# Shared feed-forward from the seventh head, its down product ahead of the last weighed values; initial fills on GpSimd, later parts of the prologue deferred

## What was changed

The fills of rows 96 and up of the query stacks (now as float words with the bit pattern of two ones) and of the key tiles move from VectorE to GpSimd. The preset transfers of counters are issued together and waited for afterwards. The masks for the sums, the count of each row and the bias product move into a part that runs after the first phase of layer 0. The first half of the first keys is loaded one phase earlier. The spare row of the key scratch is filled once more for layer 1, during the experts of layer 0. Router logits go to another bank and from head 8 to head 7; the shared feed-forward starts at head 7 instead of 9; its down product and its add stand ahead of the last weighed values and their add; the query projections stand one head later. GpSimd computes the row's inverse deviation ahead of the split of the keys.

```diff
@@ -447,24 +452,13 @@
             for d in range(DUMMIES // P):
                 for table in (*row_table, *side):
                     load(table[NTOK + d * P:NTOK + (d + 1) * P, :], blank, s["table_filled"])
-            sp.wait_ge(s["table_filled"], (NT + 1) * 32)
-            for l in range(2):
-                sp.dma_start(spare[:, 0:1], consts[0:1, 0:1]).then_inc(at[l]["k_spilled"], 16)
-                sp.wait_ge(at[l]["k_spilled"], 16)
-            for name in ("v_spilled", "q_spilled", "max_rows"):
-                sp.dma_start(spare[:, 0:1], consts[0:1, 0:1]).then_inc(common[name], 16)
-                sp.wait_ge(common[name], 16)
+            presets = (at[0]["k_spilled"], at[1]["k_spilled"], *(common[name] for name in ("v_spilled", "q_spilled", "max_rows")))
+            sp.wait_ge(s["consts_in"], 16)
+            for j, sem in enumerate(presets):
+                sp.dma_start(spare[:, NT + 2 + j:NT + 3 + j], consts[0:1, 0:1]).then_inc(sem, 16)
+            for sem in presets:
+                sp.wait_ge(sem, 16)
             sp.wait_ge(s["info_made"], 1)
-            for l in range(2):
-                if l:
-                    sp.wait_ge(s["table_filled"], (NT + 1) * 32 + 32)
-                past_rows = nc.s_assert_within(sp.snap(chunks(sp, l)[0] * B), B, B * NCH,
-                                               skip_runtime_bounds_check_because="chunks of all rows")
-                load(k_scratch[ds(past_rows, 1), :, :, 0:H // 2, :].rearrange("c a d h t -> (c a d) h t"),
-                     blank.bitcast(BF16).rearrange("p (h t) -> p h t", h=2)[0:4 * DH, 0:1, :].to_broadcast((4 * DH, H // 2, CH)),
-                     s["table_filled"])
-                load(key_scratch[ds(past_rows, 1), :, :].rearrange("c a t -> (c a) t"), blank.bitcast(BF16)[0:3, 0:CH],
-                     s["table_filled"])
 
             def rows(l):
                 z = at[l]
...
@@ -510,25 +504,23 @@
                     row_a, row_b, row_k, row_q, row_c = rows_of_phase(l, r)
                     if row_k is not None:
                         first = first_chunk(sp, row_k)
-                    if r == -1:
-                        if l == 0:
-                            sp.wait_ge(s["table_filled"], (NT + 1) * 32 + 64)
-                        wait_apart(sp, z["k_spilled"], K_SPILLS[l] + 16)
-                        keys_in(k_max, z["k_max_in"], 0, 0)
-                    if r == 0:
-                        keys_in(k_exp, z["k_exp_in"], 0, 0)
+                    if l == 0 and r == -1:
...
@@ -575,6 +567,11 @@
                             sp.dma_start(v_scratch[r + 2, ds(i, 1), :, :, :].rearrange("c p k n -> p (c k) n"),
                                          v_out[:, :, :, :].rearrange("p k h d -> p k (h d)")
                                          ).then_inc(z["v_spilled"], 16)
+                        if r == -2:
+                            wait_apart(sp, z["k_spilled"], K_SPILLS[l] + 16)
+                            keys_in(k_max, z["k_max_in"], 0, 0)
+                        if r == -1:
+                            keys_in(k_exp, z["k_exp_in"], 0, 0)
                         if row_a is not None:
                             wait_apart(sp, z["a_scores"], past("a_scores", u_a * UNITS + UNITS // 2 + 1))
                             if row_k is not None:
...
@@ -653,12 +650,22 @@
 
         @block.gpsimd
         def _(pool):
+            pool.memset(half[:, :], -0.5).then_inc(s["half_made"], 1)
             pool.memset(blank, 0.0).then_inc(s["tables_made"], 1)
-            pool.memset(half[:, :], -0.5).then_inc(s["half_made"], 1)
             pool.wait_ge(s["half_made"], 1)
-
+            for j, sem in enumerate((*added0, *ey_added)):
+                pool.dma_start(spare[:, j:j + 1], half[0:1, 0:1]).then_inc(sem, 16)
+            for j, q_ in enumerate(q_flat):
+                pool.wait_ge(s["tables_made"], 1 + j)
+                pool.memset(q_[ROW_NEG:P, :], TWO_ONES).then_inc(s["tables_made"], 1)
+            pool.wait_ge(s["consts_in"], 16)
+            for j, k_ in enumerate((k_max, k_exp)):
+                pool.wait_ge(s["tables_made"], 1 + QS + j)
+                pool.tensor_scalar(k_[ROW_NEG:P, :, :], blank[ROW_NEG:P, :].unsqueeze(1).to_broadcast((P - ROW_NEG, H, CH)),
+                                   0.0, consts[ROW_NEG:P, C_NEG + 2:C_NEG + 3], ALU.mult, ALU.add
+                                   ).then_inc(s["tables_made"], 1)
+            pool.wait_ge(s["tables_made"], 1 + QS + 2)
             for sem in (*added0, *ey_added):
-                pool.dma_start(spare[:, 1:2], half[0:1, 0:1]).then_inc(sem, 16)
                 pool.wait_ge(sem, 16)
             pool.wait_ge(s["table_filled"], (NT + 1) * 32)
             pool.wait_ge(s["info_made"], 1)
...
@@ -677,12 +684,12 @@
                             pool.wait_ge(z["front_var"], u_q + 1)
                             pool.tensor_tensor(rstd_front[:, :], var_front[:, :], half[:, :], ALU.pow
                                                ).then_inc(z["front_rstd"], 1)
-                        if row_k is not None:
-                            keys_split(r, i)
                         if row_c is not None:
                             u_c = in_all(pool, ahead, in_layer(pool, n, r - 1, i))
                             pool.wait_ge(z["var_ready"], u_c + 1)
                             pool.tensor_tensor(rstd[:, :], var[:, :], half[:, :], ALU.pow).then_inc(z["rstd_ready"], 1)
+                        if row_k is not None:
+                            keys_split(r, i)
 
                 def keys_split(r, i):
                     own = in_layer(pool, n, r + 2, i)
...
@@ -779,23 +786,25 @@
         def _(pe):
             pe.wait_ge(s["consts_made"], 1)
 
-            pe.wait_ge(s["active_made"], 3)
+            pe.wait_ge(s["active_made"], 2)
             pe.matmul(mm[0:1, 0:S // P], ones_f[:, 0:1], work[:, 2048:2048 + S // P], start=True, stop=True)
             pe.matmul(mm[0:1, 16:16 + B * NCH], work[0:B * NCH, 2064:2065], ident[0:B * NCH, 0:B * NCH],
                       start=True, stop=True).then_inc(s["active_ps"], 1)
-            pe.wait_ge(s["mask_made"], 1)
-            for t in range(TT):
-                for c in range(S // P):
-                    last = pe.matmul(mm[:, 512 + t:513 + t], mask01[:, c, t * P:(t + 1) * P], ones_b[:, 0:1],
-                                     start=(c == 0), stop=(c == S // P - 1))
-            last.then_inc(s["row_ps"], 1)
             pe.wait_ge(s["weights_in"], N_WEIGHTS * 16)
             pe.wait_ge(s["info_made"], 1)
-            pe.wait_ge(s["bv_spread"], 1)
-            for k in range(KD):
-                pe.matmul(yy[:, 0:D], xnT[:, 0, k * P:(k + 1) * P], wo[1][:, k, :], start=(k == 0), stop=False)
-            pe.matmul(yy[:, 0:D], ones_f[0:1, :], bo_row, start=False, stop=True).then_inc(s["bias_ps"], 1)
-            pe.wait_ge(s["bias_made"], 1)
+            pe.wait_ge(s["tables_made"], 1 + QS + 2)
+
+            def prologue_rest():
+                pe.wait_ge(s["mask_made"], 1)
+                for t in range(TT):
+                    for c in range(S // P):
+                        last = pe.matmul(yy[:, 512 + t:513 + t], mask01[:, c, t * P:(t + 1) * P], ones_b[:, 0:1],
+                                         start=(c == 0), stop=(c == S // P - 1))
+                last.then_inc(s["row_ps"], 1)
+                pe.wait_ge(s["bv_spread"], 1)
+                for k in range(KD):
+                    pe.matmul(yy[:, 0:D], xnT[:, 0, k * P:(k + 1) * P], wo[1][:, k, :], start=(k == 0), stop=False)
+                pe.matmul(yy[:, 0:D], ones_f[0:1, :], bo_row, start=False, stop=True).then_inc(s["bias_ps"], 1)
 
             def scores(l, r, n, ahead, first):
                 z = at[l]
...
@@ -896,8 +907,6 @@
                 def heads_transposed(u, own):
                     if l:
                         wait_apart(pe, s["y_added"], own + 1)
-                    else:
-                        wait_apart(pe, z["router_sub"], past("router_sub", u))
                     for t in range(TT):
                         pe.wait_ge(z["on_ready"], row_c * TT + TT)
                         for k in range(KD):
...
@@ -920,11 +929,20 @@
                             last = pe.transpose(t_xT[:, k, t * P:(t + 1) * P], xw[row_c % 2][:, t, k * P:(k + 1) * P], ident)
                         last.then_inc(z["xnT_ps"], 1)
 
+                def bank_free_of_row_before(u):
+                    done = own_a if row_a is not None else in_layer(pe, n, B)
+                    wait_apart(pe, z["mT_kept"], past("mT_kept", in_all(pe, ahead, done)))
+                    wait_apart(pe, z["pos_read"], past("pos_read", u))
+
                 def logits(u):
-                    pe.wait_ge(z["xnT_ready"], u * 2 + 2)
+                    if row_q is None:
+                        bank_free_of_row_before(u)
+                    else:
+                        pe.wait_ge(z["front_kept"], u_q * 2 + 2)
```

(136 more changed lines are left out.)

29 lines of the change are left out of this document (12 added, 17 removed).

## The computation

```python
x = x + L0_xattn(layernorm(x), ctx, ctx, wq, wk, wv, wo, mask)        # masked by -inf
x = x + L0_ffn(layernorm(x))       # 8 experts, top 2
x = x + L1_xattn(layernorm(x), ctx, ctx, mask, Wq, bq, ...)           # mask == 0 becomes -1e9
x = x + L1_ffn(layernorm(x))
# inside L1_ffn, h = tokens, 64 experts, top 8, capacity 128:
gu = h @ shared_gate_up_w                       # 256 -> 2 * 512
shared = silu(gu[:, :512]) * gu[:, 512:] @ shared_down_w
shared = shared * sigmoid(h @ shared_gate_w)
# routed: top 8 of softmax(h @ gate_w), rows scattered to expert slots, experts, weighed sum
out = routed + shared
```

## The kernel as it stood

| | |
|---|---|
| median of 3 runs | 1878.93 us (1877.37 to 1880.32) |
| profiled execution, time / span | 1880.36 us / 1878.5 us |
| PE matmul busy | 1388.5 us (74%) |
| DVE busy | 896.2 us (48%) |
| ACT busy | 653.4 us (35%) |
| POOL busy | 708.7 us (38%) |
| mean granted TensorE clock | 0.891 of full |

### Profiler output for the unedited kernel

How to read it: one execution, slowest core, us unless ns; L and a number is a source line. 1 busy time by engine, 2 the same in 40 slices (tenths; PEclk the granted TensorE clock), 3 DMA queues, 4 the chain that set the end, 5 groups by cost and what they waited for, 6 DMA issues and landing times. The chain is left out here.

```text
span 1878.5 us, 28866 instructions
## 1 busy us (share of the span) xinstructions
PE 1388.5 (74%) x7230; PEld 844.9 (45%) x7230; DVE 896.2 (48%) x2547; ACT 653.4 (35%) x1214; POOL 708.7 (38%) x638
## 2 busy tenths in 40 slices
PE   0368988998888378889545898988989788538850
PEld 0134544554443257777412445454454444337740
DVE  8265576667654323233225674565756643303320
ACT  0114434443435121112112564545646464103320
POOL 0010121231212364444311123654746347556671
PEclk9779999999989689999766999989989999769985
DMA  3344445354442466656544533735336331129978
GB/s 95 90 116 131 120 127 151 99 170 125 135 132 75 148 157 172 174 128 143 145 110 135 144 98 109 218 125 160 89 90 177 95 103 46 54 55 312 248 114 168
DMA packets 160668, 248.19 MB, mean 132 GB/s; under 512 B 25931, under 2 KB 127535, under 8 KB 156430
## 3 DMA queue, kind: packets, MB, share of 16 engines
q1 hardware_dynamic: 109630, 170.74, 30.9%
q0 software_dynamic: 38176, 47.72, 13.7%
q10 hardware_dynamic: 12720, 28.08, 4.1%
HBM read 148.14 MB, written 137.39 MB: 152 GB/s over the span
## 5 line engine op out<-in xcount | busy, mean ns | idle before, releaser
L714 POOL DMA_INDIRECT slot_rows<-xw_row,slots x320 | 315.6, 986 | 314.0 <-DVEq L1678 186.6
L1235 ACT ACTIVATE work<-yy 128x512 f32<-128x512 f32 x512 | 278.4, 595 | 422.8 <-PE yy L836 257.9
L1499 DVE TENSOR_REDUCE mxu<-sc 128x2 f32<-128x512 f32 x512 | 329.7, 687 | 192.6 <-PE sc L823 180.9
L823 PE MATMUL sc<-k_max,q_stack 96*128 96x256 bf16 (+1 forms) x1024 | 204.3, 296 | 63.4 <-DVE mxu L1499 40.1
L833 PE MATMUL yy<-q_stack,k_exp 102*128 102x512 bf16 x512 | 186.8, 403 | 18.9 <-ACT work L1235 8.7
L823 PEld LDWEIGHTS sc<-k_max,q_stack 96*128 96x128 bf16 (+1 forms) x1024 | 96.9, 104 | 172.6 <-DVE mxu L1499 84.3
L742 POOL DMA_INDIRECT row_table<-work,idx x72 | 111.7, 1551 | 132.3 <-DVE work L1736 118.5
L819 PE MATMUL sc<-fore,ident_b 128*128 x256 | 103.7, 405 | 58.1 <-DVE mxu L1499 38.8
L678 POOL TENSOR_TENSOR rstd_front<-var_front,half 128x4 f32<-128x4 f32 x16 | 21.5, 1342 | 314.4 <-DVE var_front L1419 314.4
L847 PE MATMUL mm<-work,v_now 128*32 128x512 f32 x1024 | 133.7, 605 | 2.0 <-DVE ot L1433 1.4
L1087 PE MATMUL sc<-work,fore 128*128 128x256 f32 x432 | 102.6, 392 | 2.7 <-issue 2.0
(11 more groups left out here) (252 smaller groups left out, 2333.1 us busy)
## 6 DMA issues: line engine op xcount, KB each, us to landing
q_stack<-q_scratch SPq DMA_DIRECT2D x96, 256.0 KB
k_max<-k_scratch SPq DMA_DIRECT2D x102, 128.0 KB, 3.4
k_exp<-k_scratch SPq DMA_DIRECT2D x102, 128.0 KB, 2.7
q_scratch<-fore SPq DMA_DIRECT2D x96, 128.0 KB
q_stack<-in_w SPq DMA_DIRECT2D x30, 384.0 KB, 5.3
slot_rows<-work ACTq DMA_DIRECT2D x8, 1284.0 KB, 6.2
work<-slot_rows SPq DMA_DIRECT2D x64, 160.5 KB, 3.8
work<-slot_rows SPq DMA_DIRECT2D x37, 265.0 KB, 3.2
```

The source lines that it names most:

```text
L714: pool.indirect_dma_start(out=slot_rows[l], out_offset=bass.IndirectOffsetOnAxis(ap=slots[b % 2][:, t, k:k + 1].bitcast(U32), axis=0), in_ ...
L823: last = pe.matmul(sc_a[v % 2][:, t, :], q_a[0:rows, h, columns], k_max[0:rows, h, :], start=bool(l), stop=bool(l) or t == 1)
L1235: act.activation(probs[:, h % RING, c, :], sc_b[c], ACT.Exp).then_inc(z["exp_done"], 1)
L1499: dve.tensor_reduce(mxu[:, 2 * (v % 2):2 * (v % 2) + 2, v // 2], sc_a[v % 2], AX.X, ALU.max).then_inc(z["a_read"], 1)
```

## Expected

It took the start to be bound by VectorE's constants, with GpSimd becoming the gate after the change. Terms 27 - 3 + 6 + 17 - 5 = 42 us saved gave 1,837 us, range 1,820 to 1,856.

## Measured

The edit saved 3.8% of the run time.

| | before | after |
|---|---|---|
| median of 4 runs each | 1878.15 us (1871.26 to 1880.32) | 1808.14 us (1801.93 to 1815.11) |
| ratio | | 0.9615, 95% interval 0.9575 to 0.9656 |
| span of the profiled execution | 1878.5 us | 1811.4 us |
| PE matmul busy | 1388.5 us | 1372.0 us |
| DVE / ACT / POOL busy | 896.2 / 653.4 / 708.7 us | 876.7 / 650.1 / 725.1 us |

The account below looks back on a forecast made before the run.

Parts of the forecast that it names:

- a sum of 42 us: Whole kernel: 27 - 3 + 6 + 17 - 5 = 42 us saved, forecast as 1,837 us.
- the 5 us set against it for the later dispatch: Last row: earlier shared steps delay its dispatch and the last scatters stay serial on GpSimd, perhaps 5 us lost.
- The start, forecast at 27 us: Kernel start: fills to GpSimd, masks, row check and bias product behind the first phase; 27 us saved.
- GpSimd's fills the gate: Start: VectorE reaches the chunk counts near 20 us; GpSimd's fills, 10.9 and up to 18 us, end near 33 us.
- The deferral's return of 3 us: Between the first two phases: the work deferred from the start returns there and costs 3 us.
- the early key load's 6 us: First score's 17.79 us key wait: loading keys ahead of queries saves perhaps 6 us in layer 0, less in layer 1.
- The end of layer 1's phases: Down product ahead of the last weighed values hides its wait and add: 2 to 3 us in about seven phases, 17 us.
- The way in which it was to be slower: Shared steps from the seventh head make TensorE wait for ScalarE every phase, fills run to 55 us: about 1,915 us; chance 0.03.
- the 48 us named: Slower case: TensorE waiting for ScalarE in all eight phases, 8 times 6 us lost against 10 us won.

## Review

### Why the prediction was wrong

The direction was right. The size was not: a sum of 42 us and 1,837 us were forecast, and 1808.1 us, 70 us less than before, were measured (67 us between the profiled spans). The main cause of the gain is the start: TensorE's first projection moved from 61.2 to 30.0 us, because the fills left VectorE's chain of constants and the masks, the row check and the bias product were deferred. The next are layer 1's phases with 25.7 us and layer 0's with 11.9 us. Against the sum, the start gave 4 us more, layer 0's phases 12 us, layer 1's 9 us, and the 5 us set against it for the later dispatch are not in the total. Times of runs with a part put back are given with their ratio to the kernel before, timed beside them; it is 0.9615 for the full change.

- **The start, forecast at 27 us, gave 31.2.** (What the forecast called TensorE's first product is the first projection; 42 small products ran before it.) The forecast made GpSimd's fills the gate, near 33 us. They ended at 22.4 us: the three memsets took 10.63 us, as forecast (10.9), but a key fill of 4096 elements took 3.7 us, not the 9 us worked out from an operation of 0.56 us over 256 elements. Between these two points lie 0.8 ns per element over some 0.35 us, an estimate, so more than half of the short one is its fixed part. The gate was VectorE's chain, with the chunk counts at 25 us instead of the forecast 20, and the context's load behind it. GpSimd's fills still had a part in it: three small operations of that chain were held until a fill ended, 7.6 us together. With only the fills put back on VectorE the first projection came at 47.6 us and the kernel took 1828.0 us (0.9700), so the fills are 17.6 us and the deferred work with the joined presets 13.6 us.
- **The deferral's return of 3 us and the early key load's 6 us came to 0.7 us together.** The first score did come 39.5 us earlier (99.56 to 60.04 us), 8.4 us beyond the first projection's gain: the 17.79 us of waiting for keys were gone, and in their place TensorE stood 5.49 us for the deferred masks and worked 4 us on the deferred products. But the first head transposes came only 31.9 us earlier, and in three runs with the same code to that point 28.1 to 29.9 us. The next loads in the queue, then the second context, were waited for: TensorE stood 6.63 us for the context. The step took a gain at the first score for one at the end of the phase. Issuing the zero fill of the key scratch, which stood in that queue, a phase earlier gave no separable gain (1801.2 us, 0.9570, intervals that overlap). What the early load gives in layer 1 was not isolated: the stretch between the two layers' phases took 452.4 us before, 455.7 us in the profiled execution after, and 445.6 to 448.8 us in five runs with the same code there.
- **The end of layer 1's phases, forecast at 2 to 3 us each and 17 us in all, was right where it was read, and wrong as the worth of the shared part.** The stretch from the transposed maximum to the head transposes shrank from 13.9 to 11.0 us in five phases and by 2.4 us in one. But the start at head 7 lengthened the heads, with the transposed maximum 1.4 to 2.6 us later in a phase, and did not shorten the end: with it alone, and the down product at the end as before, layer 1 up to the last row's slots took 563.3 us, with the whole shared part as before 545.6, with both moved 540.4. The two moves together are worth 5 us in the traces; by the ratios to the kernel before, 0.9629 without them and 0.9615 with them, it is 3 us, with intervals that overlap.
- **The later dispatch of the last row, priced at 5 us, was there and was hidden in an even sum.** Its slots come 44.6 us after the last head transposes, and 40.6 us with the shared part as before: 4 us. The kernel before had 44.9 us, with its router a head later.
- **The failed step is what the sum left out, at nothing and without a reason: the order of small steps inside the phases.** Layer 0 has no shared part and was given no gain at all. Its phases fell by 11.9 us, because the router's logits moved to another bank and a head earlier, ahead of the query projections; with layer 0's router and projections as before its phases took 426.3 instead of 409.7 us and the kernel 1826.0 us (0.9697); which of bank, head and dropped waits counts was not separated. In layer 1 the sum left out a swap of two lines on GpSimd, with the row's inverse deviation ahead of the split of the keys. The split held it back by 4.2 us in one phase of the trace before (ready at 1246.45 us, begun at 1250.62 us), though its input was there; VectorE stood for it, and TensorE for VectorE, 32.0 us in all of layer 1's phases before and 20.4 us after. With the swap undone these waits were 29.8 us and layer 1's phases took 509.4 instead of 495.8 us, though the kernel took 1817.6 us (0.9649), with overlapping intervals. The swap and the shared part leave about 7 us of layer 1's gain (26.0 us, with the last row's dispatch). These were not isolated; the router's placement in that layer is the likely owner, which is argued only, and 7 us is little more than the 6 us by which traces of the same code differ there.
- **The way in which it was to be slower, TensorE waiting for ScalarE from the seventh head on in every phase, was real in part, smaller, and at another place.** The early start alone cost 17.7 us in layer 1's phases and dispatch, against the 48 us named; the wait for ScalarE that it brought, 13.9 us, was for the exponentials at the end of the phases and not for the shared steps. The moved down product more than paid for it (22.9 us). The moves are not additive: each is judged wrongly without the other.

### What to carry to other kernels

When work is reordered on engines with fixed order, price every moved line, also the one of a microsecond: ask which engine waits for its result and what now stands ahead of it. Here a 1 us operation ahead of a split of 7.6 us (1201.0 to 1208.6 us in the trace after) was worth 13.6 us in the traces, more than both moves of the shared part together (5 us). A gain at the first wait of a stage is only a gain when the next load in the same queue is early too; read the stage's end, not its first instruction. Take a rate for a long operation from a long one.

### What the runs showed of the hardware

- Some VectorE operations were held while GpSimd filled tiles. A tensor_scalar over 256 elements took 2.61 us and ended at 14.83 us as GpSimd's memset ended at 14.68; one over 64 elements took 1.98 us and ended at 18.61 us as a key fill ended at 18.57; one over 16 took 3.59 us and ended at 22.41 us as the next fill ended at 22.37. With the fills on VectorE they took 0.27, 0.18 and 0.16 us. Together they cost some 7.6 us of the start's chain. Two others over 16 elements, which began at 18.65 and 18.74 us, just as a fill began at 18.66 us, took 0.17 and 0.16 us and were not held. A tensor_reduce of the uint8 mask beside the same memset took 4.42 us, as alone (4.41 us). The Trainium skill, "Advanced Engine Details and Errata", section "VectorE Performance Modes", says that VectorE's second port is shared with GpSimd and that the two-port instructions and GpSimd's block each other; the trace agrees, with three tensor_scalar held and the reduction not, though no run here shows which mode each was in.
- GpSimd took 3.51 us for a memset of 32x4096 float words (10.63 us for three). VectorE's rows show 6.88 us for the same bytes as 8192 bf16 elements, but the rows begin at 3.98, 12.52 and 21.06 us, 8.54 us apart, with 1.66 to 1.74 us of idle ahead of each that waits for nothing in the profile. So the price of this fill is read from the distance of its rows and not from their length. Where a fill is bf16, filling it as float words with the bit pattern of two halves the elements.
